# ScalarE's order in an attention step: source rows before the gates' tanh, exponentials before the feature copies

## The edit

`features` is split. Its first half, now `sources`, comes right after `messages`, ahead of the gates' tanh. `factors` (exponentials and scaled rows of the present batch) comes before the second half, the copies of the next batch's transposes. No instruction is added or removed; the other engines' programs are the same.

```diff
-            def features(b, k):
+            def sources(b, k):
 
                 h = k % 2
                 for i in range(B):
@@
                 act.wait_ge(at_g[k], 4 * B * (b - k + 4))
                 ea = G4[k].rearrange("p (j w) -> p j w", w=WG)[:, :, 2 * D:WG]
                 S.copy(ea7[h][:, 0:B * ED].rearrange("p (j w) -> p j w", w=ED), ea).then_inc(at_ea, 1)
+
+            def features(b, k):
+
+                h = k % 2
                 act.wait_ge(at_t, 2 * b + 1)
                 S.copy(ftS[h][:, 0:512], psT[0][:, :]).then_inc(at_c, 1)
                 act.wait_ge(at_t, 2 * b + 2)
@@
                 if before:
                     messages(s - 1, kb)
+                if after:
+                    sources(s + 1, (k + 1) % 4)
                 if before:
                     rz = gates[kb % 2][:, :, 0:2 * D]
                     act.wait_ge(gr_p, 7 * s + 7)
                     S.activation(rz, rz, ACT.Tanh, scale=0.5).then_inc(gr_sig, 1)
+                if now:
+                    factors(s, k)
                 if after:
                     features(s + 1, (k + 1) % 4)
-                if now:
-                    factors(s, k)
                 if before:
                     n = parts(kb)[2]
                     act.wait_ge(gr_n, 2 * s)
                     S.activation(n, n, ACT.Tanh).then_inc(gr_tanh, 1)
 
+            sources(0, 0)
             features(0, 0)
```

## What the kernel has to compute

```python
lin_x = x @ W_lin.T + b_lin
feat = jnp.concatenate([x[src], edge_weights, x[dst]], axis=1)
h = jax.nn.relu(feat @ W_att1.T + b_att1)
scores = (h @ W_att2.T + b_att2)[:, 0]
m = jax.ops.segment_max(scores, src, num_segments=num_nodes)
e = jnp.exp(scores - m[src])
denom = jax.ops.segment_sum(e, src, num_segments=num_nodes)
alpha = e / denom[src]
msg = jax.ops.segment_sum(alpha[:, None] * lin_x[dst], src, num_segments=num_nodes)
gi = x @ W_ih.T + b_ih
gh = msg @ W_hh.T + b_hh
...
r = jax.nn.sigmoid(i_r + h_r)
z = jax.nn.sigmoid(i_z + h_z)
n = jnp.tanh(i_n + r * h_n)
new_h = (1.0 - z) * n + z * msg
```

## Baseline

| what | value |
|---|---|
| median of the runs | 3600.04 us |
| the profiled execution: its own time, its span | 3593.77 us, 3592.0 us |
| busy over the span | PE 66%, PEld 58%, DVE 61%, ACT 32%, POOL 65% |
| first and last batch's scatters begin | 2528.30 us, 3568.62 us |
| granted clock by stretches of 200 us from 2600 us to 3400 us | 0.81, 0.78, 0.79, 0.80 of full speed |
| ACT, 2600 to 3400 us, busy in 200 us | 99.00 to 103.66 us |
| POOL, 2600 to 3400 us, busy in 200 us | 141.03 to 147.93 us |
| ACT in one step: seven scaled rows L751; copies L739, L741, L742 | 1.78 us; 0.58, 0.48, 0.27 us |
| ACT in one step: the gates' tanh L761; the copy L737 | 0.95 us; 0.27 us |
| TensorE in one step: layer-one products L954 and L955 | from 3017.43 us to about 3024 us |

### One profiled run, no edit

The page is one execution under the profiler, slowest core; times in us unless marked ns, Lnnn a source line. Parts: engine busy times, 40 slices in busy tenths (PEclk is TensorE's granted clock), DMA queues, the critical chain, the costliest instruction groups (busy, mean ns, idle before and its releaser), DMA issues.

```text
span 3592.0 us, 55082 instructions
## 1 busy us (share of the span) xinstructions
PE 2366.5 (66%) x11346; PEld 2090.8 (58%) x11347; DVE 2176.6 (61%) x7064; ACT 1143.4 (32%) x3773; POOL 2336.6 (65%) x2372
## 2 busy tenths in 40 slices
PE   3131777786787776777784667886666666666664
PEld 1020677775777775666673556786555555555553
DVE  7896755554555544998784222112776667767676
ACT  0292111111111111111114663112555454554553
POOL 0001777776777776777773777776677776777775
PEclk7555555555555555555555555555788777877877
DMA  7004811111111122775447999785000100000100
GB/s 152 0 1 147 86 52 52 52 52 42 53 49 56 50 58 59 206 214 152 137 142 219 263 262 231 200 214 121 20 23 23 24 23 22 23 23 23 24 23 14
DMA packets 457315, 322.22 MB, mean 90 GB/s; under 512 B 320145, under 2 KB 354446, under 8 KB 457138
## 3 DMA queue, kind: packets, MB, share of 16 engines
q1 hardware_dynamic: 243122, 176.17, 18.1%
q0 software_dynamic: 75328, 76.20, 9.9%
q10 hardware_dynamic: 138688, 68.17, 6.6%
HBM read 191.73 MB, written 136.45 MB: 91 GB/s over the span
## 4 chain that ended last, share of the span: by engine, by line
POOL 21%; PE 18%; issue 16%; DMA 15%; DVE 8%; ACT 7%; SPq 2%; ACTq 1%; POOLq 0%; DVEq 0%
POOL space L511 21%; DMA space<-t_y,srct_i 7%; DMA space<-t_h 6%; PE psum L973 6%; PE psum L926 3%; PE psum L878 3%; ACT space L734 2%; PE psum L942 2%; DVE scr L1529 2%; ACT space L722 2%; DVE scr L1520 1%; PE psum L954 1%; PE psum L955 1%; ACTq L734 1%; ACT scr L751 1%
## 5 line engine op out<-in xcount | busy, mean ns | idle before, releaser
L511 POOL DMA_INDIRECT space<-t_y,srct_i x1176 | 1162.0, 988 | 633.1 <-issue 321.6
L878 PE MATMUL psum<-space 128*128 x4704 | 1089.9, 425 | 0.1
L878 PEld LDWEIGHTS psum<-space 128*128 128x128 f32 x4704 | 1028.7, 330 | 15.4 <-issue 0.2
L1367 DVE TENSOR_SCALAR space<-iota_n,drel,space 128x128 f32<-128x128 f32 x2352 | 642.7, 360 | 521.5 <-PE psum L880 512.6
L659 ACT ACTIVATE space<-psum,space 128x64 f32<-128x64 f32 x1176 | 256.6, 329 | 1363.9 <-PE psum L880 1363.9
L515 POOL DMA_INDIRECT out_dram<-scr,lst x392 | 398.0, 1015 | 197.0 <-issue 127.9
L511 POOL DMA_INDIRECT big<-t_xr,lst x392 | 386.0, 985 | 175.4 <-issue 131.2
L511 POOL DMA_INDIRECT space<-t_dst,lst x392 | 383.5, 978 | 119.5 <-issue 119.5
L926 PE MATMUL psum<-space 128*128 x1568 | 363.4, 425 | 0.0
L926 PEld LDWEIGHTS psum<-space 128*128 128x128 f32 x1568 | 342.8, 330 | 4.9
L876 PE MATMUL psum<-zeros_b 128*128 128x64 bf16 x336 | 78.1, 232 | 389.1 <-POOLq L566 212.5
(11 more groups left out here) (373 smaller groups left out, 2898.2 us busy)
## 6 DMA issues: line engine op xcount, KB each, us to landing
t_y<-space ACTq DMA_DIRECT2D x147, 256.0 KB, 2.3
space<-t_h SPq DMA_DIRECT2D x113, 256.0 KB, 3.0
work<-t_y SPq DMA_DIRECT2D x98, 256.0 KB
space<-t_rel SPq DMA_DIRECT2D x112, 224.0 KB, 4.0
space<-t_y,srct_i POOLq DMA_INDIRECT x1176, 2.4
t_dst<-space ACTq DMA_DIRECT2D x57, 256.0 KB, 4.0
t_dst<-work ACTq DMA_DIRECT2D x56, 256.0 KB, 4.3
t_y<-space SPq DMA_DIRECT2D x49, 256.0 KB, 2.1
```

The lines of the kernel that those rows point to most:

```text
L511: pool.indirect_dma_start(out=dst_ap, out_offset=None, in_=table, in_offset=bass.IndirectOffsetOnAxis(ap=idx, axis=0)).then_inc(s, 16)
L878: T.matmul(acc[:, bass.ds(off[B + i], D)], hotf[m][:, i * P:(i + 1) * P], ring_w[:, bass.ds(off[i], D)], start=False, stop=False)
L1367: v.tensor_scalar(hotf[m][:, i * P:(i + 1) * P], iota_n[:, :], drel[:, c:c + 1], wst[:, c:c + 1], ALU.is_equal, ALU.mult).then_inc(s.hot, 1)
```

## On the chip

Run time went down by 1.3%.

The changed kernel takes 3554.53 us, median of 4 runs (3547.74 to 3560.0), beside 3601.26 us for the kernel before (3599.3 to 3609.0): a ratio of 0.9868, 95% interval 0.985 to 0.9887. The forecast was 3550 us, range 3530 to 3588.

What follows compares the result with a forecast made beforehand. The prediction took the attention stage to become bound by GpSimd's 14 transfers a batch: 45 us of its waits for rows plus 5 us for the first and last steps, 3600 - 50 = 3550 us, range 3530 to 3588.

Steps and rivals of the forecast that it cites:

- That the compute loop, not GpSimd, bounded the kernel before: Attention stage: a step loops through TensorE, ScalarE and VectorE in 18.9 us; GpSimd's 14 transfers take 18.05 us a batch.
- That both halves shorten the loop: the transposes 3.97 us earlier, the exponential 4.5 us earlier: Attention step: transposes follow gate products without their 3.97 us wait; the exponential starts at about 3012.7 instead of 3017.18.
- the smaller of the two sides' savings: Attention step: VectorE side saves up to 4 us, TensorE side about 1.5 us; the smaller counts.
- The 165.7 us that VectorE waited for the exponential: Attention stage: VectorE's total wait for ScalarE's exponential, which stands behind the copies although its arguments are ready earlier.
- That a step would become about 17.4 us long: Attention stage: an 18.9 us step would become about 17.4 us, if GpSimd allowed all of it.
- The saving of 1.5 us: Attention step, TensorE side: copies end near 3015.9 instead of 3017.3, so layer-one products start 1.4 to 1.5 us sooner.
- That GpSimd caps the gain, with 18.05 us a batch, and that its wait for finished rows could go, hardly more: Attention stage: GpSimd's 14 transfers become the limit; of its 50.8 us waiting for finished rows, 45 us is taken.
- 45 us in the steps and 5 us in the first and last ones: Attention stage: 45 us from GpSimd's wait for rows, 5 us from first and last steps, where GpSimd has half the work.
- That a wait for gathers ahead of tanh and exponential could hold back the rows and make the kernel slower: Attention steps: late gathers delay new rows, 0.5 us in each of 56 steps, 3628 us; slower by over 0.3%: 0.05.

## Afterwards

### Why the prediction was right, and where its terms were off

The time was forecast as 3550 us and came out as 3554.53, a gain of 46.7 us between medians where 50 had been forecast. The cause is this: before the change a step of the attention stage was a loop through TensorE, ScalarE and VectorE, in which the transposes of the next batch waited for seven source rows that ScalarE took up only after the gates' tanh. With the source rows moved under the gate products the loop becomes short enough that GpSimd's indirect transfers, 14 a batch, are the limit, and the gain ends there. With the source rows moved alone the kernel took 3548.7 us, the whole gain.

Nearly all of it was gained in one step of four. Most steps run in a hardware loop of four steps a pass, and from one step's messages to the next one's (L722) the four took 18.29, 18.63, 18.65 and 21.61 us before, in the mean of 11 passes, and 18.40, 18.87, 18.07 and 18.38 us after: 3.5 us less a pass, 3.2 of them in the last. That step is the one in which VectorE stands some 2.5 us before its next instruction, with no wait for another engine. One such turn and the wait of GpSimd behind it, in the kernel before:

```profile
3027.13 0.31 DVE L1480 SCALAR_TENSOR_TENSOR space<-psum,w2bc 128x144 f32<-128x144 f32 x1 [2.37 <-issue]
```

```profile
3047.49 1.02 POOL L515 DMA_INDIRECT out_dram<-scr,lst  x1 [3.14 <-DVE scr L1567]
```

After the change VectorE still stands there (26.8 us in 11 waits), but the shorter loop has room for it. In the other three steps the loop before, though it was the limit, was hardly longer than GpSimd's batch.

**That the compute loop, not GpSimd, bounded the kernel before.** Right. With three of seven scatters left out of every batch the kernel before took 3596.35 us, a ratio of 0.9991 (0.9975 to 1.0006).

**That both halves shorten the loop: the transposes 3.97 us earlier, the exponential 4.5 us earlier.** The first half is right: with the source rows early the transposes don't wait for them any more. Where GpSimd is the limit they wait for the landing gather instead (50 times, 152.3 us); with three scatters of each batch left out they follow the gate products at once. The second half is where the reasoning was loose. The prediction took the smaller of the two sides' savings, which fits the two moves together. It did not ask what each half does alone. The exponentials ahead of the source rows, without the first half, make the kernel slower, 3674.97 us, since two more microseconds of work stand ahead of the rows that TensorE waits for. Behind the first half the early exponentials gain nothing. With GpSimd as the limit the kernel takes 3548.7 us without them and 3554.53 us with them, and the intervals of the ratios overlap (0.983 to 0.988, 0.985 to 0.9887). With three scatters of each batch left out it takes 3462.67 us without and 3470.29 us with them, ratios of 0.958 and 0.9632 to the kernel before, so there they likely cost some 0.5%. The 165.7 us that VectorE waited for the exponential were a wait beside the one that set the step.

**That a step would become about 17.4 us long.** This was mis-sized by 0.5 us, out of sight because GpSimd is the limit. With three scatters of each batch left out the step takes 16.85 us in the mean (19.03 before), and the kernel 3470.29 us. The saving of 1.5 us was right for an ordinary step: the first three of a pass took 18.5 us in the mean before and 17.0 us with three scatters left out. The rest comes from the fourth, which went from 21.61 to 16.91 us. Before, VectorE stood 27.0 us in 11 waits for nothing but its own next instruction, once in each pass:

```profile
DVE space L1480 <- issue: 27.0, 11, 2.7
```

In the whole change with three scatters left out that is 5.2 us in 2. The prediction subtracted 1.5 us from a mean step and left this in. Why these waits went is open, and they needn't go for a short step: with the source rows moved alone and three scatters left out VectorE still stands 26.7 us in 11 waits, and the step takes 16.61 us. There the layer-one products are shorter, 306 and 297 ns in the mean against 438 and 413 ns, at a higher granted clock.

**That GpSimd caps the gain, with 18.05 us a batch, and that its wait for finished rows could go, hardly more.** Right as the mechanism, and this is the step that carried the number. The account, over the 784 indirect transfers of the stage, which lasts from ScalarE's first instruction of attention to the end of the span: GpSimd's waits for VectorE's rows fell from 69.1 to 22.5 us, 46.6 us less; its short gaps ahead of scatters from 127.9 to 118.3 us, 9.6 less; its gathers' own time by 3.2 us; and the scatters' own time rose from 398.0 to 411.6 us, 13.6 more. Together 45.8 us less, and the stage is 45.9 us shorter (1067.9 against 1113.8 us). The sum of the prediction was 45 us in the steps and 5 us in the first and last ones. Measured, the first scatter comes 4.4 us sooner after the stage's start (45.7 against 50.1 us), and from there to the last scatter it takes 1006.7 us instead of 1048.0, 41.3 us less. So both terms are near, the first 4 us too large. The prediction had the waits right and left the smaller terms out, the shorter gaps and the longer scatters, and it is luck that they nearly cancel: a batch took 18.4 us in the mean, not the 18.05 us read from one batch without a wait.

**That a wait for gathers ahead of tanh and exponential could hold back the rows and make the kernel slower.** The wait came, and did no harm. ScalarE waits 51 times for the landing gather, 227.1 us in all, with tanh and exponential behind it. But from there to the finished rows it is short. VectorE's timeline of the changed kernel, the last pass of new rows (start, us):

```profile
3024.93 0.63 DVE L1574 SCALAR_TENSOR_TENSOR scr<-space 128x448 f32<-128x448 f32 x1
```

The rows stand ready at 3025.56 us, and GpSimd asks for them at 3033.57 us, 8 us later, when it has prepared seven gathers. Between 2560 and 3520 us it waited for rows once, 1.2 us.

**Why the scatters grew** is not settled. Between 2600 and 3440 us 79 of 639 indirect transfers took over 1.1 us in the changed kernel, and 46 of 610 before. All 79 overlap one of VectorE's six passes of 448 elements a step, each with both inputs in SBUF, the memory that the engines work from; of the 560 short ones 61 do. Before, all 46 long ones and 128 of the 564 short ones do, so such an overlap goes with every long transfer and doesn't always make one. In the changed kernel the step keeps its place against GpSimd's batch, and the reset gate's passes meet the third scatter nearly every time: 45 of the 79 are third scatters. The Trainium skill, page "SBUF — State Buffer", section "Who interferes with whom", says that an instruction of VectorE with two SBUF inputs contends with a GpSimd instruction that reads SBUF; the overlaps agree with it if preparing an indirect transfer reads SBUF in that sense, which no run shows, and no run took the passes away. What a run did rule out as the cause of the long third scatter is VectorE's copy of seven exponentials, which falls into it: with the copy on ScalarE 44 third scatters were as long, and the scatters' mean stayed at 1046 ns (1050 with it), while the kernel took 3545.86 us.

### What to carry to other kernels

Where an engine's program is a fixed order, look for work that is ready early and stands behind a wait, and move it into the idle time ahead of that wait; here seven source rows of 2.43 us bought 46 us over 56 steps. Before counting what a shorter loop saves, add up the engine outside the loop: its own time a batch is the new floor, and the total of its waits in the old profile is nearly all that can be had. Look at the steps one by one too: here a mean of 19.03 us hid three steps at GpSimd's pace and a fourth 3 us longer. And try the halves of a reordering apart: of these two, one gives everything, and the other alone costs 2%.

### What the runs showed of the hardware

Most indirect gathers and scatters of 128 rows take GpSimd 0.94 to 1.03 us, and the next one starts 0.30 us later; 14 of them took 18.05 us in a batch before the change that had no wait. Where GpSimd is the limit the scatters take 1046 to 1050 ns in the mean, and 990 to 1015 ns where it has time to wait (990 with the exponentials alone moved, 1015 before the change).

The granted clock of TensorE moved with the order of ScalarE's instructions, in means over 200 us that mix its two levels, 1.2 and 2.4 GHz. From 2600 to 3400 us it was 0.78 to 0.81 of full speed before the change, 0.78 to 0.80 after, 0.81 to 0.83 with the source rows moved alone, and 0.74 to 0.76 in the kernel in which the transposes waited up to 6.8 us for the source rows. With three scatters of each batch left out it was 0.80 to 0.82 with the whole change and 0.84 to 0.87 with the source rows alone.

In one step before the change TensorE stood 3.97 us, up to 3014.65 us: the granted clock was 1.00 from 3007 to 3013 us and 0.50, the lower level, from 3014 to 3022 us, over the transposes and most of the layer-one products. The same 128x128 transposes took 382 ns in the mean before, 336 ns after, and 276 ns in the changed kernel with three scatters left out, where they follow the gate products without a wait (granted clock 1.00 from 3022.8 to 3024.0 us in one step). In that kernel the layer-one products then stand behind a wait of 4.3 us and run at 0.50 (3028.2 to 3034.0 us); with the source rows alone and three scatters left out they stand behind 1.8 us and run at 1.00 (3008.8 to 3012.5 us).
